# The decay fills of a state-space scan, as pairs of 64-row matmuls in two row tiles

## What was changed

A round's 128 rows are sorted so that the rows of four channels e stand in rows 0 to 63 and those of the other four in rows 64 to 127. The eight matmuls over 128 rows become eight over 64 rows, alternating between the upper and the lower row tile; the upper tile writes the first bank of `ps_a`, the lower the second. `a_sel` holds four selections of 128 columns in place of eight, made by 8 VectorE instructions in place of 16, and its DRAM image is half as large and filled by 16 transfers in place of 32. For the new row order each chunk's pieces are stored by six transfers in place of three, and each `mov` is loaded by six in place of three.

```diff
--- before.py
+++ after.py
@@ -135,9 +135,9 @@
         vecs = sb1("vecs", [128, LAYERS, 2])
         sel_y = sb1("sel_y", [64, 2, HB])
         minus = sb1("minus", [128, 2])
-        own = sb1("own", [128, 16])
+        own = sb1("own", [128, 8])
         a_val = sb1("a_val", [128, LAYERS, 8, NS], BF)
-        a_sel = sb1("a_sel", [128, 8, 8, 128], BF)
+        a_sel = sb1("a_sel", [128, 8, 4, 128], BF)
         mov = sb1("mov", [128, 2, 8, WC // 2], BF)
         dxb = sb1("dxb", [128, 2, SUB // 2, 512])
         bst = sb1("bst", [128, 2, 2, SUB // 2, 128])
@@ -155,10 +155,10 @@
         b_rows = dram("b_rows", (2, WC, 128))
         dx_image = dram("dx_image", (2, CHUNK // 2, 128, 512))
         b_image = dram("b_image", (2, 2, CHUNK // 2, 128, 128))
-        pieces = dram("pieces", (2, 3, 128, WC), BF)
+        pieces = dram("pieces", (2, 2, 3, 2, 32, WC), BF)
         y_image = dram("y_image", (2, CHUNK, 128, 512))
         y_rows = dram("y_rows", (2, CHUNK, 64, D))
-        a_image = dram("a_image", (LAYERS - 1, 128, 8, 1024), BF)
+        a_image = dram("a_image", (LAYERS - 1, 128, 8, 512), BF)
 
         ps_u = ssm.enter_context(nc.psum_tensor("ps_u", [128, NCHAIN, 512], F))
         ps_a = ssm.enter_context(nc.psum_tensor("ps_a", [128, 8, 128], F))
@@ -404,19 +404,22 @@
             def store_pieces(c):
                 for p in PAIRS:
                     if p.k == c.k - 2:
-                        sp.wait_ge(mov_loaded[p.p % 2], 48 * movs_to(p.p)[p.p % 2])
+                        sp.wait_ge(mov_loaded[p.p % 2], 96 * movs_to(p.p)[p.p % 2])
                 for j, (piece, eng, n) in enumerate(((hi, act_pre, by_act(c, "hi")), (mid, act_pre, by_act(c, "mid")), (lo, dve_pre, by_dve(c, "lo")))):
                     sp.wait_ge(eng, n)
-                    sp.dma_start(pieces.ap()[c.k % 2, j, :, 0:HB * c.n], piece[:, 0:HB * c.n]).then_inc(pieces_stored, 16)
+                    for half in range(2):
+                        sp.dma_start(pieces.ap()[c.k % 2, :, j, half, :, 0:HB * c.n], piece[64 * half:64 * half + 64, 0:HB * c.n]).then_inc(pieces_stored, 16)
 
             def load_mov(p):
 
-                sp.wait_ge(pieces_stored, 48 * (p.k + 1))
+                sp.wait_ge(pieces_stored, 96 * (p.k + 1))
                 if p.p > 1:
                     sp.wait_ge(fill_done, 8 * (PAIRS[p.p - 2].subs[-1] + 1))
-                source = pieces.ap()[p.k % 2].rearrange("d (r g) n -> (d r) g n", g=8)
-                for first, rows in ((0, 48), (48, 48), (96, 32)):
-                    sp.dma_start(mov[first:first + rows, p.p % 2, :, 0:HB * p.n], source[0:rows, :, HB * p.off:HB * (p.off + p.n)]).then_inc(mov_loaded[p.p % 2], 16)
+                for r in range(2):
+                    source = pieces.ap()[p.k % 2, r].rearrange("d s (j g) n -> (d s j) g n", g=8)
+                    for first, rows in ((0, 24), (24, 24), (48, 16)):
+                        sp.dma_start(mov[64 * r + first:64 * r + first + rows, p.p % 2, :, 0:HB * p.n], source[0:rows, :, HB * p.off:HB * (p.off + p.n)])\
+                          .then_inc(mov_loaded[p.p % 2], 16)
 
             def store_rows(c, rows, made, signal):
                 wait(sp, spread, 128 * (c.k - 1))
@@ -503,7 +506,7 @@
                         if l + 1 < LAYERS and i == LAYER_SUBS[l][-1]:
 
                             if g == 0:
-                                sp.wait_ge(a_spread, 512)
+                                sp.wait_ge(a_spread, 256)
                             sp.wait_ge(fill_done, 8 * i + g + 1)
                             sp.dma_start(a_sel[:, g, :, :].rearrange("p e n -> p (e n)"), a_image.ap()[l, :, g, :]).then_inc(sel_loaded[g], 16)
                 for n in CHUNKS[s.k + 1:s.k + 3]:
@@ -527,20 +530,21 @@
                 if G == 12:
                     for l in range(LAYERS - 1):
                         zero(a_image.ap()[l])
-                if 20 <= G < 36:
-
-                    half, e8 = (G - 20) // 8, (G - 20) % 8
+                if 20 <= G < 28:
+
+                    j = G - 20
+                    at = 128 * (j % 4) + 64 * (j // 4)
                     if G == 20:
                         sp.wait_ge(a_act, 8)
                         sp.wait_ge(image_zero, 3 * IMAGES)
                     for l in range(LAYERS - 1):
-                        sp.dma_start(a_image.ap()[l, 8 * half + e8:128:16, :, 128 * e8 + 64 * half:128 * e8 + 64 * half + 64], a_val[8 * half + e8:128:16, 1 + l, :, :]).then_inc(a_spread, 16)
+                        sp.dma_start(a_image.ap()[l, j:128:8, :, at:at + 64], a_val[j:128:8, 1 + l, :, :]).then_inc(a_spread, 16)
                 if s.k + 1 == NCH and s.tau == 1:
...
@@ -856,10 +860,10 @@
             less_hi(CHUNKS[0])
             less_mid(CHUNKS[0])
             dve.wait_ge(a_act, 4)
-            for j in range(16):
-
-                half, e8 = j // 8, j % 8
-                nc.vector.tensor_scalar(out=a_sel[:, :, e8, 64 * half:64 * half + 64], in0=a_val[:, 0, :, :], scalar1=own[:, j:j + 1], scalar2=None, op0=ALU.mult).then_inc(sel_made, 1)
+            for j in range(8):
+
+                half = j // 4
+                nc.vector.tensor_scalar(out=a_sel[:, :, j % 4, 64 * half:64 * half + 64], in0=a_val[:, 0, :, :], scalar1=own[:, j:j + 1], scalar2=None, op0=ALU.mult).then_inc(sel_made, 1)
             for s in STEPS:
                 G = s.G
                 dve.wait_ge(u_done, G + 1)
@@ -1140,16 +1144,20 @@
             def decay_round(u, g):
                 if u.l == 0:
                     if u.i == 0 and g == 0:
-                        pe.wait_ge(sel_made, 16)
+                        pe.wait_ge(sel_made, 8)
                 elif u.i == LAYER_SUBS[u.l][0]:
                     pe.wait_ge(sel_loaded[g], 16 * u.l)
                 p = PAIR_OF[u.i]
                 if g == 0:
-                    pe.wait_ge(mov_loaded[p.p % 2], 48 * movs_to(p.p)[p.p % 2])
+                    pe.wait_ge(mov_loaded[p.p % 2], 96 * movs_to(p.p)[p.p % 2])
                 wait(pe, exp_done, 8 * u.i + g)
                 first = HB * (u.off - p.off)
-                for e8 in range(8):
-                    last = nc.tensor.matmul(ps_a[:, e8, 0:HB * u.n], a_sel[:, g, e8, :], mov[:, p.p % 2, g, first:first + HB * u.n], start=True, stop=True)
+                for j in range(4):
+                    for r in range(2):
+
+                        rows = slice(64 * r, 64 * r + 64)
+                        last = nc.tensor.matmul(ps_a[:, 4 * r + j, 0:HB * u.n], a_sel[rows, g, j, :], mov[rows, p.p % 2, g, first:first + HB * u.n], start=True, stop=True,
+                                                tile_position=(64 * r, 0))
                 last.then_inc(fill_done, 1)
 
             def inputs(s):
@@ -1369,7 +1377,7 @@
         o["skip_w"][np.arange(128), l, np.concatenate([swapped(e), D + swapped(e)])] = chan(i["L0_tok_D"][l], l)
     o["vecs"] = v
     al = np.stack([(swapped(a) if l % 2 else a).reshape(8, 8, NS) for l, a in enumerate(np.asarray(i["L0_tok_A_log"]))], axis=1)
-    o["a_log"] = np.broadcast_to(al[None], (len(PIECES) * 2, 8, LAYERS, 8, NS)).reshape(128, LAYERS, 8 * NS)
+    o["a_log"] = np.broadcast_to(al.reshape(2, 1, 1, 4, LAYERS, 8, NS), (2, len(PIECES), 2, 4, LAYERS, 8, NS)).reshape(128, LAYERS, 8 * NS)
 
     wq = np.asarray(i["L0_attn_wqv_w"]).reshape(3, 4, 2, D, D)
     o["w_q"] = np.zeros((128, 2, NHP, 128), f)
@@ -1421,12 +1429,12 @@
             for b8 in range(8):
                 y[c, s, b8, s, c, b8] = 1.0
     o["sel_y"] = y.reshape(64, 2, HB)
-    own = np.zeros((len(PIECES), 16, 2), f)
+    own = np.zeros((2, len(PIECES), 8, 2), f)
     for n, (a, _) in enumerate(PIECES):
-        own[n, :, 0] = 0.0 if a == 0 else -1.0
-        own[n, :, 1] = -1.0 if a == 2 else 0.0
+        own[:, n, :, 0] = 0.0 if a == 0 else -1.0
+        own[:, n, :, 1] = -1.0 if a == 2 else 0.0
     o["minus"] = own.reshape(128, 2)
-    o["own"] = (np.arange(128)[:, None] % 16 == np.arange(16)[None, :]).astype(f)
+    o["own"] = (np.arange(128)[:, None] % 8 == np.arange(8)[None, :]).astype(f)
     o["zero"] = np.zeros((1, 4096), f)
     half_of = np.repeat(np.arange(2), D)
     e = np.arange(D).reshape(8, 8).T.reshape(D)
```

More of the change, by code:

```diff
@@ L542, in _ @@
                     sp.wait_ge(b_stored, rows_stored(NCH - 1))
-                    sp.wait_ge(pieces_stored, 48 * NCH)
+                    sp.wait_ge(pieces_stored, 96 * NCH)
                     for tile, name in LATER:
@@ L599, in act_one @@
                 act.wait_ge(act_pre, by_act(c, "exp"))
-                wait(act, pieces_stored, 48 * c.k)
+                wait(act, pieces_stored, 96 * c.k)
                 nc.scalar.activation(onepe[:, cols], ez[:, cols], ACT.Identity, bias=1.0).then_inc(act_pre, 1)
@@ L842, in less_mid @@
                 dve.wait_ge(act_pre, by_act(c, "mid"))
-                wait(dve, pieces_stored, 48 * c.k)
+                wait(dve, pieces_stored, 96 * c.k)
```

## The computation

```python
def _ssm_layer(x, A_log, Dp, W_dbc, W_dt, b_dt):
    A = -jnp.exp(A_log)                                   # [64 channels e, 64 states n]
    dbc = jnp.einsum('ble,ce->blc', x, W_dbc)
    delta, Bm, Cm = jnp.split(dbc, [DT_RANK, DT_RANK + N_STATE], axis=-1)
    delta = jax.nn.softplus(jnp.einsum('blr,er->ble', delta, W_dt) + b_dt)
    dA = jnp.exp(delta[..., None] * A)                    # the decay: [b, l, e, n]
    dBx = (delta * x)[..., None] * Bm[:, :, None, :]
    ...                                                   # scan: h = dA * h + dBx
    y = jnp.einsum('blen,bln->ble', hs, Cm)
    return y + Dp * x
for i in range(NUM_LAYERS):
    x = _ssm_layer(...)
    if i < NUM_LAYERS - 1:
        x = x.reshape(b, l // 2, 2, d).mean(axis=2)
```

## Where the time went without the edit

| what | value |
|---|---|
| time, median of 3 runs | 1516.06 us (1515.79 to 1517.1) |
| the profiled execution: time / span | 1511.53 us / 1509.7 us |
| busy share of the span: PE, DVE, ACT, POOL | 84%, 71%, 64%, 72% |
| chain that ended last, by engine | PE 37%, DVE 36%, ACT 14%, issue 8% |
| chain, lines of the scan | PE ps_u 14%, DVE h 9%, ACT decay 7%, PE ps_a 7% |
| 60 to 940 us (880 us of the scan): busy PE, DVE, ACT, POOL | 768, 592, 678, 779 us |
| granted TensorE clock, whole span | 0.978 |
| waits from 60 to 940 us: PE weight load of ps_a <- ACT decay | 317.5 us |
| waits from 60 to 940 us: POOL m <- DVE h | 90.7 us |

### Profiler output for the unedited kernel

How to read it: one execution, slowest core, us unless ns; L and a number is a source line. 1 busy time by engine, 2 the same in 40 slices (tenths; PEclk the granted TensorE clock), 3 DMA queues, 4 the chain that set the end, 5 groups by cost and what they waited for, 6 DMA issues and landing times.

```text
span 1509.7 us, 26232 instructions
## 1 busy us (share of the span) xinstructions
PE 1260.7 (84%) x10074; PEld 545.1 (36%) x10074; DVE 1075.3 (71%) x1339; ACT 959.8 (64%) x1232; POOL 1087.0 (72%) x760
## 2 busy tenths in 40 slices
PE   3688889888888988889887888479888878889985
PEld 2333434334343433343433343133222222224743
DVE  3477676766767667666674666369999999998346
ACT  3688777777777768777775887246555545552042
POOL 0489898898989888989896899437677767772003
PEclk9999999999999999999999999789999999999988
DMA  6655544444354363543435435310000000000000
GB/s 184 199 164 165 161 123 119 125 134 131 97 143 122 110 192 101 141 123 108 122 116 157 145 134 154 98 68 1 0 0 1 0 0 1 0 0 2 2 0 14
DMA packets 171979, 138.12 MB, mean 91 GB/s; under 512 B 63256, under 2 KB 137428, under 8 KB 170960
## 3 DMA queue, kind: packets, MB, share of 16 engines
q1 hardware_dynamic: 171856, 136.45, 30.4%
HBM read 90.68 MB, written 65.35 MB: 103 GB/s over the span
## 4 chain that ended last, share of the span: by engine, by line
PE 37%; DVE 36%; ACT 14%; issue 8%; DMA 2%; SPq 2%; POOL 1%; DVEq 0%; POOLq 0%; ACTq 0%
DVE diff L383 16%; PE ps_u L1167 14%; DVE h L873 9%; ACT decay L659 7%; PE ps_a L1152 7%; DVE dist L959 4%; DVE ps_u L879 3%; PE ps_y L1182 3%; ACT h L665 2%; PE P L1274 2%; PE P L1261 2%; PE P L1330 2%; PE ps_pre L1135 1%; POOL m L1053 1%; ACT ysb L671 1%
## 5 line engine op out<-in xcount | busy, mean ns | idle before, releaser
L1053 POOL TENSOR_TENSOR m<-decay,h 128x512 f32<-128x512 f32 x642 | 807.8, 1289 | 162.6 <-DVE h L873 100.5
L873 DVE TENSOR_TENSOR h<-ps_u,m 128x512 f32<-128x512 f32 x642 | 403.7, 684 | 281.4 <-PE ps_u L1167 280.7
L659 ACT ACTIVATE decay<-ps_a 128x1024 f32<-128x1024 f32 (+2 forms) x440 | 445.4, 1012 | 72.2 <-PE ps_a L1152 66.1
L1152 PEld LDWEIGHTS ps_a<-mov,a_sel 128*128 128x128 bf16 x3520 | 199.6, 99 | 424.1 <-ACT decay L659 332.2
L1249 PE MATMUL P<-dist,sel_key 128*64 128x496 f32 x992 | 306.1, 593 | 53.9 <-ACT dist L773 34.2
L383 POOL TENSOR_TENSOR diff<-q_all,k_all 128x992 f32<-128x992 f32 x93 | 258.1, 2788 | 113.3 <-DVE dist L959 69.4
L1152 PE MATMUL ps_a<-mov,a_sel 128*128 128x128 bf16 (+2 forms) x3520 | 274.7, 222 | 62.6 <-ACT decay L659 35.7
L383 DVE TENSOR_TENSOR diff<-q_all,k_all 128x992 f32<-128x992 f32 x155 | 304.2, 2016 | 3.2 <-ACT q_all L746 3.2
L1167 PE MATMUL ps_u<-dxb,bst 32*128 32x512 f32 x1736 | 251.3, 647 | 61.4 <-DVE ps_u L879 60.5
L773 ACT ACTIVATE dist<-diff 128x992 f32<-128x992 f32 x201 | 201.9, 1027 | 154.8 <-DVE diff L383 123.6
L1182 PE MATMUL ps_y<-h,cst 128*32 128x512 f32 x1736 | 233.2, 609 | 5.9 <-ACT ysb L671 4.9
(11 more groups left out here) (128 smaller groups left out, 754.2 us busy)
## 6 DMA issues: line engine op xcount, KB each, us to landing
y_image<-ysb SPq DMA_DIRECT2D x124, 256.0 KB, 2.0
dxb<-dx_image SPq DMA_DIRECT2D x54, 512.0 KB, 3.7
bst<-b_image SPq DMA_DIRECT2D x107, 128.0 KB, 3.7
mov<-pieces SPq DMA_DIRECT2D x50, 192.0 KB, 4.2
dx_image<-in_zero SPq DMA_DIRECT2D x2, 2048.0 KB, 13.3
a_image<-in_zero SPq DMA_DIRECT2D x2, 2048.0 KB, 14.1
a_sel<-a_image SPq DMA_DIRECT2D x16, 256.0 KB, 4.6
mov<-pieces SPq DMA_DIRECT2D x25, 128.0 KB, 4.7
```

The costliest lines, as they stand in the source:

```text
L659: nc.scalar.activation(decay[:, u.i % RING, 0:u.n, :, 8 * g:8 * g + 8].rearrange("p t b e -> p (t b) e"), ps_a[:, :, 0:HB * u.n].rearrange ...
L873: nc.vector.tensor_tensor(out=h[:, G % 2, c, :], in0=ps_u[:, c, :], in1=m[:, c, :], op=ALU.add).then_inc(add_done, 1)
L1053: nc.gpsimd.tensor_tensor(out=m[:, c, :].rearrange("p (b e) -> p b e", e=D), in0=decay[:, s.i % RING, s.G - FIRST_STEP[s.i], 8 * c:8 * c + ...
L1152: last = nc.tensor.matmul(ps_a[:, e8, 0:HB * u.n], a_sel[:, g, e8, :], mov[:, p.p % 2, g, first:first + HB * u.n], start=True, stop=True)
```

## A guess before measuring

Two loops of nearly the same length were taken to hold the scan: GpSimd's three multiplies, 3.87 us a step, and the chain through the decay rounds. Sum: -23 + 5 = -18 us, so 1498 us, 8 times in 10 between 1476 and 1519.

## Measured

The edit cost 3.7% of the run time.

The change makes the kernel slower: 1570.12 us median (1568.96 to 1577.39, five runs) against 1515.79 us, a ratio of 1.0374 (95% interval 1.0352 to 1.0396). The profiled execution has a span of 1575.4 us, before 1509.7 us.

A forecast was written before the change was run, and what follows sets the result against it.

The forecast's parts named there:

- Later the extra issues of SyncE hide behind its waits: SyncE after the start: the added transfer issues were to cost nothing, being covered by time SyncE waits anyway.
- perhaps 1 us: Changes of layer: a cost of perhaps 1 us, with half the issues of the A image going away.
- The start: Path up to the first step: seven more load issues of mov at about 0.62 us, some 4 us added.
- The fill: Eight matmuls of a decay round: two row tiles overlap, 0.42 us in place of 0.62, 0.20 us less.
- The net gain: Scan from 60 to 940 us: some 145 fills on the chain save 29 us, of which 23 us are kept.
- the term for what is taken back: Scan steps only slightly longer than GpSimd's 3.87 us: GpSimd takes over, so 23 of 29 us are kept.
- strongest way to the other side: TensorE: pairs do not overlap, or shorter fills idle it and its clock falls; about 1530 us; slower by over 0.2% 0.18.

## Review

### Why the prediction was wrong

Forecast was 1498 us, 18 us faster, with a range of 1476 to 1519; measured 1570.1 us, 54 us slower than the 1515.8 us of before. Below, a fill is the eight matmuls of one decay round, and `mov` is the tile that they read; the pieces of delta get there through DRAM, by stores and then loads that SyncE issues in order. The steps are differences of the ratio to before, times 1516 us:

| kernel | time, us | ratio | step, us |
|---|---|---|---|
| row tiles with their smaller selections, transfers of before | 1502.4 | 0.9903 | -15 |
| and six loads of `mov` in place of three | 1506.0 | 0.9926 | +3.5 |
| and six stores of pieces, each of 64 neighbouring rows | 1518.1 | 1.0026 | +15 |
| the change: the same six stores, each to 2 x 32 rows apart in DRAM | 1570.1 | 1.0374 | +53 |

The ratios are taken from all executions of a session, so the steps add up to 57 us where the medians are 54 us apart. The first three kernels keep the instructions but not the result: the rows of `mov` do not match the selections, and A is made one. The change with A made one and nothing else took 1576.0 us, ratio 1.0391 (1.0336 to 1.0446), so the values do not explain the steps. The intervals of the first two rows overlap.

**The main cause of the slower time is the shape of the changed stores.** Each writes 64 rows as two runs of 32 far apart, on two of the 16 DMA engines (DMA share 0.13). The six stores of a chunk stand in line there, so the last piece lands 8.2 us (at the start) or 8.5 us (at 241 us) after its issue, where before it landed in 1.7 us and with six stores to 64 neighbouring rows in 2.1. SyncE waits for this landing before it issues the loads of `mov`: 54.0 us in 15 waits, against 2.8 us in two with neighbouring rows. TensorE then stood 30.2 us for `mov`, against 2.0. With each of the six stores cut in two of 32 rows, at the same DRAM addresses, the last one landed in 1.55 us and the kernel took 1532.8 us, ratio 1.0111.

- The failed step: "Later the extra issues of SyncE hide behind its waits", with "perhaps 1 us" for the layer changes. It priced the changed stores as issues only, and never asked how long they take to land. Two things were in it: the shape of the stores with its late landing, 53 us, and three more stores a chunk in front of the loads, 15 us, which do not hide either. How these 15 us come about stays open: TensorE waited only 2.0 us for `mov` there, ScalarE 12.7 us for stores of `y_image` in place of 6.9, and the granted clock from 60 to 940 us was 0.97 in place of 0.99. For the six loads the step held: they add 3.5 us in all, and the first inputs came 4.8 us later with them (51.8 against 47.0 us).
- The start was forecast 4 us later; the first step's inputs came 12 us later (59.1 against 46.9 us). The extra issues were in the sum, but the landing, 8.23 against 1.66 us, was not.
- The fill was forecast at 0.42 us instead of 0.62 and took 0.40. The pairs do overlap. The net gain was forecast at 23 us, after 6 us for steps in which GpSimd takes over, and measured at 15 with the tiles alone: the term for what is taken back was too small. What took over on the chain of waits is a loop of 3.84 us without a fill: the inputs, VectorE's three adds and the fourth block. The fills' part of that chain fell from 96 to 28 us of 880, while VectorE's rose by 85.
- The prediction's strongest way to the other side was that TensorE falls idle and its clock drops, for about 1530 us. The clock did fall, to 0.94 of full speed from 60 to 940 us (0.99 before), but with the tiles alone it stood at 0.98 and the kernel was faster. The lower clock followed the pauses for `mov`: behind 2.70 us of idle time the first fill still took 0.40 us, the next one 0.61 and the inputs 2.09 us in place of 1.14. The Trainium skill, page "TensorE: Matmul & The Clock Gate", Part 1, says that the clock follows how busy the engine has been, and the trace agrees. TensorE's busy time for the same matmuls was 1210.3 us, against 1189.1 with six stores to neighbouring rows, and the first inputs came 6 us later (59.1 against 53.1). How the pauses, the slow matmuls and the start share the 53 us was not separated.
- With the change's transfers kept and the matmuls put back to 128 rows the kernel took 1587.0 us, ratio 1.0446, more than the change: the row tiles were not what cost.

### What to carry to other kernels

When a change of layout re-cuts a transfer, look at the outermost dimension of both of its sides and at its landing, not only at its issue: of six stores of 64 KB each the last landed 2.1 us after its issue when they went to neighbouring rows, and 8.2 us when their view had a leading dimension of 2. A queue that issues everything in order turns such a landing into a late load for whoever comes behind, and three more stores in it cost 15 us here even where they landed fast. And before a saving on one loop is counted in full, find the next loop: here one of 3.84 us stood right behind it.

### What the runs showed of the hardware that was not expected

- Six stores of 64 rows, each to two separate runs of 32 rows, had the DMA engines 13% busy and the last landed 8.2 us after its issue; as twelve stores of 32 rows the same bytes had landed 1.55 us after the last issue.
- The issue of a load of `mov` of 24 rows took SyncE 0.77 to 0.85 us in the chain from 238 to 260 us, one of 16 rows 0.60 us, and one of 48 rows before 0.62 us: smaller transfers were not cheaper to issue.
- Eight matmuls of 64 rows and 128 columns, in pairs over two row tiles, took 0.40 us at the full clock and 0.61 us at the lower one; eight of 128 rows took 0.62 us at the full clock. The gain lies in the overlap: a single matmul lasts 228 ns in the change, 222 before.
